# The usual case of the slot loops: one branch in place of two, and the sums' signal as an increment behind a drain

## The edit

On each of the four compute engines a third register, `wide_`, holds the sum of the two numbers, and one branch on it encloses both old branches. Its `Else` is the short end (`usual`), now the last thing in the slot loop; the short end also stands inside, for a group that needs the loop of the second branch alone. On TensorE the two closing matmuls with zeros moved into the outer branch; in its `Else` the token `agg_done`, which ScalarE waits for ahead of aggT, is given by `sem_inc` behind the drain of the short end. The diff, with ScalarE's and GpSimd's parts, which have the same form as VectorE's and TensorE's, left out:

```diff
@@ -366,7 +366,9 @@
             engine.reg_mov(reg, least)
             rest = engine.alloc_register(f"rest{g}_{engine.engine.name}")
             engine.reg_mov(rest, (more + EIGHT - 1) // EIGHT)
-            return reg, rest
+            wide_ = engine.alloc_register(f"wide{g}_{engine.engine.name}")
+            engine.reg_mov(wide_, least + more)
+            return reg, rest, wide_
 
         def take(engine, token):
 
...
@@ -1439,14 +1453,7 @@
                     for half_ in range(2):
                         normalise(step, half_)
 
-                with dve.If_cmp(reg, BASE, "IS_GT"):
-                    dve.wait_ge(sem["gathered"], (gathers + BASE) * 2)
-                    pick(g, LEAST)
-                    for step in range(BASE, LEAST + 2):
-                        dve_step(step)
-                    pairs(LEAST + 2)
-                    last_normalise(STEPS - 1)
-                with dve.Else():
+                def usual():
                     dve_step(BASE, picks=False)
                     last_normalise(BASE)
                     dve.drain()
@@ -1455,27 +1462,40 @@
                     dve.sem_inc(sem["pvar_ready"], 1 * (STEPS - LEAST))
                     dve.sem_inc(sem["onehot_ready"], PICKS - LEAST)
 
-                with dve.If_cmp(rest, 0, "IS_GT"), dve.Fori(0, rest):
-                    dve.wait_ge(sem["summed"], (done + STEPS) * 2)
-                    cross_out(g)
-                    maxima(g)
-                    their_places(g, rest_value[:], rest_index[:])
-                    dve.drain()
-                    with dve.Fori(0, EIGHT) as c:
-                        for u in range(UNITS):
-                            ins = v.tensor_scalar(rest_onehot[:, u], every_node[:], rest_index[:, u, bass.ds(c, 1)], None,
-                                                  ALU.is_equal)
-                        ins.then_inc(sem["rest_picked"], 1)
-                        take(dve, "rest_gathered")
-                        for two in range(HALF):
-                            message_stats(1, two)
+                with dve.If_cmp(wide_, BASE, "IS_GT"):
+                    with dve.If_cmp(reg, BASE, "IS_GT"):
+                        dve.wait_ge(sem["gathered"], (gathers + BASE) * 2)
+                        pick(g, LEAST)
+                        for step in range(BASE, LEAST + 2):
+                            dve_step(step)
+                        pairs(LEAST + 2)
+                        last_normalise(STEPS - 1)
+                    with dve.Else():
+                        usual()
+
+                    with dve.If_cmp(rest, 0, "IS_GT"), dve.Fori(0, rest):
+                        dve.wait_ge(sem["summed"], (done + STEPS) * 2)
+                        cross_out(g)
+                        maxima(g)
+                        their_places(g, rest_value[:], rest_index[:])
                         dve.drain()
-                        message_variances(1).then_inc(sem["rest_var"], 1)
-                        take(dve, "rest_rstd")
-                        for u in range(UNITS):
-                            ins = message_normed(rest_z, 1, u)
-                        ins.then_inc(sem["rest_normed"], 1)
-                        take(dve, "rest_summed")
+                        with dve.Fori(0, EIGHT) as c:
+                            for u in range(UNITS):
+                                ins = v.tensor_scalar(rest_onehot[:, u], every_node[:], rest_index[:, u, bass.ds(c, 1)], None,
+                                                      ALU.is_equal)
+                            ins.then_inc(sem["rest_picked"], 1)
+                            take(dve, "rest_gathered")
+                            for two in range(HALF):
+                                message_stats(1, two)
+                            dve.drain()
+                            message_variances(1).then_inc(sem["rest_var"], 1)
+                            take(dve, "rest_rstd")
+                            for u in range(UNITS):
+                                ins = message_normed(rest_z, 1, u)
+                            ins.then_inc(sem["rest_normed"], 1)
+                            take(dve, "rest_summed")
+                with dve.Else():
+                    usual()
 
             def mix(a=None, z_=None, g=None):
 
...
@@ -2012,12 +2032,7 @@
                         aggregate(step - 1, (half_,))
                     aggregate(step)
 
-                with pe.If_cmp(reg, BASE, "IS_GT"):
-                    for step in range(BASE, LEAST + 2):
-                        pe_step(step)
-                    pairs(LEAST + 2)
-                    last_sums(STEPS - 1)
-                with pe.Else():
+                def usual():
                     pe_step(BASE, gathers=False)
                     last_sums(BASE)
                     pe.drain()
@@ -2025,23 +2040,35 @@
                     pe.sem_inc(sem["summed"], 2 * (STEPS - LEAST))
                     pe.sem_inc(sem["z_ready"], 2 * (STEPS - LEAST))
 
-                with pe.If_cmp(rest, 0, "IS_GT"), pe.Fori(0, rest), pe.Fori(0, EIGHT):
-                    take(pe, "rest_picked")
-                    for k in range(NB):
-                        for u in range(UNITS):
-                            ins = nc.tensor.matmul(ps_rest[k][:, u * P:(u + 1) * P], rest_onehot[:, u, k * P:(k + 1) * P],
-                                                   ident16[:], start=True, stop=True)
-                    ins.then_inc(sem["rest_turned"], 1)
-                    take(pe, "rest_seeded")
-                    gather_half(1, 0)
-                    gather_half(1, 1).then_inc(sem["rest_gathered"], 1)
-                    take(pe, "rest_msg")
-                    aggregate_half(1, 0)
-                    aggregate_half(1, 1).then_inc(sem["rest_summed"], 1)
-
-                for b in range(2):
-                    ins = nc.tensor.matmul(bank_d[:, b].rearrange("p (a d) -> p a d", a=HALF), zero16[:], zeros, start=False, stop=True, skip_group_check=True)
-                ins.then_inc(sem["agg_done"], 1)
+                with pe.If_cmp(wide_, BASE, "IS_GT"):
+                    with pe.If_cmp(reg, BASE, "IS_GT"):
+                        for step in range(BASE, LEAST + 2):
+                            pe_step(step)
+                        pairs(LEAST + 2)
+                        last_sums(STEPS - 1)
+                    with pe.Else():
+                        usual()
+
+                    with pe.If_cmp(rest, 0, "IS_GT"), pe.Fori(0, rest), pe.Fori(0, EIGHT):
+                        take(pe, "rest_picked")
+                        for k in range(NB):
+                            for u in range(UNITS):
+                                ins = nc.tensor.matmul(ps_rest[k][:, u * P:(u + 1) * P], rest_onehot[:, u, k * P:(k + 1) * P],
+                                                       ident16[:], start=True, stop=True)
+                        ins.then_inc(sem["rest_turned"], 1)
+                        take(pe, "rest_seeded")
+                        gather_half(1, 0)
+                        gather_half(1, 1).then_inc(sem["rest_gathered"], 1)
+                        take(pe, "rest_msg")
+                        aggregate_half(1, 0)
+                        aggregate_half(1, 1).then_inc(sem["rest_summed"], 1)
+
+                    for b in range(2):
+                        ins = nc.tensor.matmul(bank_d[:, b].rearrange("p (a d) -> p a d", a=HALF), zero16[:], zeros, start=False, stop=True, skip_group_check=True)
+                    ins.then_inc(sem["agg_done"], 1)
+                with pe.Else():
+                    usual()
+                    pe.sem_inc(sem["agg_done"], 1)
 
             def fold_weights(some):
 
```

More of the change, by code:

```diff
@@ L430, in slots @@
             def slots(g):
-                reg, rest = slots_of(sp, g)
+                reg, _, _ = slots_of(sp, g)
                 def next_slot(step):
@@ L540, in slots @@
             def slots(g):
-                reg, rest = slots_of(pool, g)
+                reg, rest, wide_ = slots_of(pool, g)
                 done = g * STEPS
@@ L586, in pairs @@
                         pool.sem_inc(sem["diag_ready"], 2 * left)
-                with pool.If_cmp(reg, BASE, "IS_GT"):
-                    pool_step(LEAST)
-                    pool_step(LEAST + 1)
-                    pairs(LEAST + 2)
-                    last_diagonals()
-                with pool.Else():
+                def usual():
                     diagonals(BASE, 0)
@@ L599, in slots @@
                     pool.sem_inc(sem["last_diag_ready"], 2)
[L601 to L605, removed]
+                with pool.If_cmp(wide_, BASE, "IS_GT"):
+                    with pool.If_cmp(reg, BASE, "IS_GT"):
+                        pool_step(LEAST)
+                        pool_step(LEAST + 1)
+                        pairs(LEAST + 2)
+                        last_diagonals()
+                    with pool.Else():
+                        usual()
```

(47 more changed lines are left out.)

## The computation

```python
def _L2_gnn_ref(node_features, adjacency, W1, b1, g1, be1, W2, b2, g2, be2):
    m_j = jnp.einsum('bnd,do->bno', node_features, W1[:D])
    m_i = jnp.einsum('bnd,do->bno', node_features, W1[D:])
    pre = m_j[:, None, :, :] + m_i[:, :, None, :] + b1
    msg = jax.nn.gelu(_layernorm(pre, g1, be1), approximate=False)
    agg = jnp.einsum('bijo,bij->bio', msg, adjacency)
    upd_in = jnp.concatenate([node_features, agg], axis=-1)
    return _layernorm(upd_in @ W2 + b2, g2, be2)
# x = x + layer2(relu(layernorm(x)), adj), after layers 0 and 1 and ahead of layer 3
```

## The kernel as it stood

| | us |
|---|---|
| time, median of 3 runs | 494.91 (493.78 to 495.02) |
| the profiled execution's own time | 495.42 |
| its span, slowest core (core 3) | 493.7 |
| spans of all cores | 485.0 to 493.7 |
| TensorE matmul busy, of the span | 367.5 (74%) |
| VectorE busy | 352.5 (71%) |
| ScalarE busy | 272.2 (55%) |
| GpSimd busy | 203.4 (41%) |
| mean granted TensorE clock, core 3 | 0.848 |

### One profiled run, no edit

One profiled execution on the slowest core, in us unless ns is written; L12 is line 12 of the kernel. 1 busy time (PEld: TensorE's weight loads), 2 busy tenths in 40 slices (PEclk: granted clock), 3 DMA queues, 4 the chain that ended last, 5 costly groups with the idle time before them and its releaser, 6 DMA issues.

```text
span 493.7 us, 8658 instructions; the slowest of 8 cores (485.0 to 493.7 us)
## 1 busy us (share of the span) xinstructions
PE 367.5 (74%) x2835; PEld 317.9 (64%) x2835; DVE 352.5 (71%) x1210; ACT 272.2 (55%) x728; POOL 203.4 (41%) x177
## 2 busy tenths in 40 slices
PE   1734175489457999859566499998799986689997
PEld 1524122369445899754346399998579975579996
DVE  3849869878989886867999959982989644952111
ACT  3642095797336865368544944344577537676532
POOL 6103105541453995532827132112199653592110
PEclk9975555689659999985767799999989999599999
DMA  6196000010002120000000000012322000000001
GB/s 138 27 257 155 7 0 1 0 45 5 2 0 71 64 62 5 5 1 0 1 0 2 0 0 3 1 50 84 109 65 66 4 6 3 1 1 1 0 1 44
DMA packets 20878, 15.90 MB, mean 32 GB/s; under 512 B 3984, under 2 KB 17936, under 8 KB 20816
## 3 DMA queue, kind: packets, MB, share of 16 engines
q1 hardware_dynamic: 20816, 15.16, 11.1%
HBM read 13.97 MB, written 1.18 MB: 31 GB/s over the span
## 4 chain that ended last, share of the span: by engine, by line
PE 52%; DVE 23%; ACT 7%; issue 4%; SPq 4%; DMA 4%; DVEq 4%; POOL 1%; ACTq 0%
PE n_bank_d L1945 7%; PE n_bank_d L2131 4%; PE n_bank_d L2132 4%; PE n_bank_d L2133 4%; PE n_bank_b L1922 4%; PE n_bank_c L1922 3%; DMA all_W<-in_L_gnn_W 3%; PE n_bank_b L2258 2%; PE n_bank_c L2133 2%; PE n_bank_c L2132 2%; PE n_bank_c L2131 2%; PE n_bank_a L1965 2%; DVE v_over_past L1270 2%; DVE n_bank_a L1385 2%; PE n_bank_b L1932 1%
## 5 line engine op out<-in xcount | busy, mean ns | idle before, releaser
L557 POOL TENSOR_TENSOR v_prstd<-v_pvar,all_neg_half 128x8 f32<-128x8 f32 x22 | 38.9, 1770 | 46.1 <-DVE v_pvar L1381 46.1
L643 POOL TENSOR_TENSOR v_fT_low<-v_fT_whole,v_fT 128x256 fp32r<-128x256 f32 (+1 forms) x26 | 23.6, 909 | 68.8 <-ACT v_fT L821 68.8
L1777 DVE TENSOR_TENSOR v_sd_low<-v_sd_whole,v_sd 128x512 fp32r<-128x512 f32 x16 | 14.0, 880 | 37.8 <-ACT v_sd L806 37.7
L551 POOL TENSOR_TENSOR v_diag<-v_value,all_ident 128x512 f32<-128x512 f32 x40 | 40.9, 1043 | 0.0
L1945 PE MATMUL n_bank_d<-v_diag,v_msg 128*128 128x128 f32 x320 | 39.8, 278 | 0.0
L2131 PE MATMUL n_bank_c<-all_l_w,v_fT 128*128 128x256 f32 x112 | 39.5, 352 | 0.0
L1945 PEld LDWEIGHTS n_bank_d<-v_diag,v_msg 128*128 128x128 f32 x320 | 37.6, 192 | 0.4
L873 ACT ACTIVATE v_msg<-n_bank_a 128x512 f32<-128x512 f32 x44 | 25.2, 592 | 21.9 <-PE n_bank_a L1965 18.0
L2133 PE MATMUL n_bank_c<-all_l_w,v_fT_low 128*128 128x256 f32 x112 | 32.6, 291 | 0.0
L2132 PE MATMUL n_bank_c<-v_l_w_low,v_fT 128*128 128x256 f32 x112 | 32.5, 291 | 0.0
L1385 DVE SCALAR_TENSOR_TENSOR n_bank_a<-n_bank_b,v_prstd,all_bc_L_gnn_g 128x128 f32<-128x128 f32 x96 | 26.0, 351 | 4.7 <-POOL v_prstd L557 4.6
(11 more groups left out here) (377 smaller groups left out, 1280.5 us busy)
## 6 DMA issues: line engine op xcount, KB each, us to landing
v_spread<-slot_rows SPq DMA_DIRECT2D x20, 256.0 KB, 3.3
v_adj<-in_adj SPq DMA_DIRECT2D x8, 256.0 KB, 7.7
v_adj_l<-in_adj SPq DMA_DIRECT2D x8, 256.0 KB, 3.5
v_ring<-in_x SPq DMA_DIRECT2D x2, 512.0 KB, 9.8
out_x<-v_xout SPq DMA_DIRECT2D x8, 128.0 KB, 1.9
v_wu<-in_L_gnn_wu SPq DMA_DIRECT2D x4, 192.0 KB, 3.1
v_spread<-over_rows SPq DMA_DIRECT2D x2, 256.0 KB, 3.6
all_W<-in_L_gnn_W SPq DMA_DIRECT2D x2, 128.0 KB, 12.4
```

The lines of the kernel that those rows point to most:

```text
L551: nc.gpsimd.tensor_tensor(diag[step % 2][:, some], value[:, some, rank:rank + 1].broadcast_to((P, HALF, D)), ident[:].rearrange("p (a d) - ...
L557: nc.gpsimd.tensor_tensor(prstd[:, step % 2], pvar[:], minus_half, ALU.pow).then_inc(sem["prstd_ready"], 1)
L643: return nc.gpsimd.tensor_tensor(low, whole, high, ALU.subtract)
```

## Expected

TensorE was taken to bound the kernel at the ends of both slot loops. Two gains of 1.1 us made 2.2 us, less 0.2 us for register moves: 492.9 us from 494.91, range 491.4 to 494.6.

## On the chip

The kernel needs nearly the same time, 0.49% less.

The kernel after takes 492.28 us, the median of 20 runs (489.48 to 503.0), beside 494.92 us of the kernel before, median of 20 (491.93 to 498.61). The ratio is 0.9951, 95% interval 0.9930 to 0.9971, so 0.5% faster, 2.4 us, or 1.4 to 3.5 us. The ratio leaves out the 2 of the 20 runs, 498.37 and 503.0 us, in which cores of one die ran slower and at a lower clock, and so comes out a little smaller than the 2.6 us between the medians. The profiled execution took 491.86 us, its slowest core (core 5) 489.9 us, and all cores 484.8 to 489.9 us. Busy times hardly moved: TensorE 369.8, VectorE 352.8, ScalarE 272.9, GpSimd 203.0 us.

A forecast was written before the change was run, and what follows sets the result against it.

The forecast's parts named there:

- The place and the kind of gain at the ends: End of both slot loops: TensorE bounds the kernel, goes on about 1.1 us earlier each time; VectorE, awaiting the update, follows.
- The jump at 0.5 us per group: TensorE behind the last sums: of 0.84 and 0.92 us issue, 0.35 us stays, so 0.5 us goes per group.
- Two matmuls with zeros at their full 0.60 us per group: TensorE behind the last sums (L2043): removing the two closing matmuls saves 2 x 0.60 us over both groups.
- 2.2 us less 0.2 us: Both loop ends: 2 x 1.1 us gained, less 0.2 us in all, with one register move more in each slots_of.
- The other three engines off the path: ScalarE, VectorE and GpSimd at the loop ends: the jumps they lose are off the path, since they wait there.
- a new one that longer code might add: Instruction-fetch stalls like VectorE's 0.86 us amid L1385: two or three on the path give about 495.3 us; slower, chance 0.07.

## Afterwards

### Why the forecast of 492.9 us came true, and which steps of it did not

The main cause of the measured 2.4 us (0.5%, 1.4 to 3.5 us) lies in two places, as far as the traces show. At the ends of the two slot loops TensorE no longer jumps over the rest loop and no longer runs two closing matmuls, and VectorE reads the update 0.58 and 0.89 us sooner behind the last sums, 1.47 us together (mean of eight cores). In the second loop VectorE no longer stands still for about 0.86 us in the middle of its normalising. The loop up to the last sums is shorter by that: 0.47 us between these two kernels (51.68 and 51.21 us), 0.87 us between four kernels with that stall (52.21 us) and four without it (51.34 us). Ends and loop together make 1.9 to 2.3 us.

Less of the 0.87 us is the stall itself than it seems. From the first of the eight equal instructions that the stall splits to TensorE's first of the 16 matmuls that come next (L1952 before, L1972 after), it was 3.50 us in the four kernels with the stall and 3.12 us in the four without, only 0.38 us: without the stall TensorE starts about 1.0 us behind the last of the eight, with it 0.3 us. On the 22 and 30 cores whose clock stayed up in these sums the loop differs by 0.35 us (51.55 and 51.19 us). Most of the rest goes with TensorE's clock, as told below.

And the two parts do not add up cleanly. Taken as the mean of the eight cores' spans against the kernel before, with its 95% interval, the change on TensorE alone brought 0.7 ± 0.5 us, where its ends had 1.5 us; the change on the other three engines alone brought 0.1 ± 0.8 us, though the stall was gone; and a never executed copy of code on VectorE alone brought 1.8 ± 0.5 us. So both places are shown to act, and the size of each in the whole is open.

- **The place and the kind of gain at the ends: right.** The forecast said that TensorE's chain sets the time there and that VectorE, waiting for the update, passes it on. With the change on TensorE alone the ends came to 6.63 and 3.83 us from 7.19 and 4.77; with it on the other three engines alone they stayed at 7.19 and 4.72.
- **The jump at 0.5 us per group: right.** It had been taken from VectorE's 0.95 us of issue at the same place. With the one branch, but the matmuls with zeros back, TensorE's issue behind the last sums was 0.41 us where it had been 0.84 and 0.92, so the jump had cost 0.43 and 0.51 us. VectorE's own issue fell from 0.95 to 0.42 us.
- **Two matmuls with zeros at their full 0.60 us per group: wrong, the term that was mis-sized.** With both branches kept and a drain with an increment in place of the matmuls, ScalarE got its token about 0.6 us earlier (1.22 and 1.26 us behind the last sum, not 1.80), but the ends fell only by 0.16 and 0.37 us. With the one branch in place the zeros cost TensorE 0.10 us: 0.41 + 0.59 + 0.87 us of issue, zeros and the eight next matmuls with them, 0.71 + 1.06 us of issue and the eight matmuls without. The other 0.49 us of their 0.59 came back as issue ahead of the next matmuls and as a slower start of these. The sum of the forecast, 2.2 us less 0.2 us, should have been about 1.5 us for these ends.
- **The other three engines off the path: wrong for VectorE.** The forecast put what they lose at nothing, since they wait there. The jump at VectorE's end is off the path, but the stall in its second loop, 0.73 to 1.27 us on each of the 24 cores of the kernel before and of two more kernels whose VectorE was as before, was on it. The forecast had read this stall and used it only as the size of a new one that longer code might add. The longer code took an old one away. With VectorE alone put back the stall returned on all eight cores and the loop was 52.34 us, not 51.21. The longer code did add one too, of 0.38 us in the chain of waits behind the first loop, and took another of 0.38 us away behind the second.
- **The two errors cancelled, and that is luck.** The ends gave about 0.5 us less than the forecast's 2.0 us, the second loop gave 0.5 to 0.9 us that was not in the sum, and the time came out 0.6 us below the forecast.

The stall is one of the placement of instructions, not of the branches' number. The kernel before with one dead copy of VectorE's short end, which is never executed, lost the stall on all eight cores and took 0.9953 of the time (0.9924 to 0.9983), though every jump was still taken. So the part of the gain that lies there isn't owed to what the change means to do; another edit of the same length on VectorE could bring it, or take it back. The Trainium skill, "Runtime: NRT & Kernel Launch", section "Instruction fetch mechanics", says that instructions are fetched ahead in sequence, in blocks, and that a taken branch whose target lies outside the blocks at hand waits for a fetch by DMA. The traces agree in kind: the stall comes at the sixth of VectorE's instructions behind a taken branch, 0.8 us into a run of equal ones, ends for no reason that the profile shows, and goes when the code's length changes. But the branch itself was 4.4 us earlier (393.67 and 398.09 us in the kernel before), and VectorE had stood waiting for TensorE for 2.3 us of these. That it is a block's fetch was not measured.

The other part of the 0.87 us is TensorE's clock. In 10 of the 32 cores with the stall, and in 2 of the 32 without, the last sums of the second group took 9.0 us in place of 7.3, with a granted clock of 0.79 over an 8 us window of one such core against 1.00 on another core in the same window, which is a stretch at 1.2 GHz within one at 2.4; just before it TensorE had stood waiting for VectorE's normalising. That is (10 - 2) / 32 x 1.7 = 0.4 us in the mean. That the stall lowers the clock is an association over 64 cores, not an experiment.

### What to carry to other kernels

Ahead of counting a removed instruction at its full time, ask what ran beneath it: behind a drain, small matmuls cover work that otherwise shows as issue, here 0.49 of 0.59 us. Price a taken jump from an engine that makes the same one in the same trace; here the forecast took 0.5 us from VectorE's row, and 0.43 and 0.51 us on TensorE and 0.53 us on VectorE were measured. And where "issue" splits a run of equal instructions on every core at the same place, treat it as a stall of code placement: a change of the code's length may remove it or make one, so a dead copy of the same length is the control that tells such a gain from that of the change itself. Look for the other stalls that the same shift moves. And where stretches are added up to a time, hold the sum against the mean of all cores over many runs: the slowest core's interval here was too wide to refuse any of seven sums, and the mean of the cores refused four of six.

### What was unexpected of the hardware

- A taken jump over a loop at the end of a stage cost TensorE 0.43 and 0.51 us and VectorE 0.53 us, and little of it is in the branch's own record, 56 and 63 ns on VectorE: its next instruction started 0.54 us behind the branch's start. The Trainium skill, "Advanced Engine Details and Errata", section "Control Flow Timing", has about 51 ns for an unconditional branch and about 108 ns for a compare-and-branch. The record here is shorter than the latter, and the time until work goes on about five times as long; the measurement decides.
- Behind a drain the next matmul started 0.41 us after the last sums' modelled end when it was a bf16 one with zeros, and 0.71 us after it when it was an f32 one of the next stage, whose group of eight then took 1.06 us in place of 0.87. What fills the 0.3 us was not tried.
- A stall of VectorE of 0.7 to 1.5 us came at the same instruction on all eight cores of four programs, and on none of the eight cores of a program that executes the same instructions as one of them.
